# Second cross attention of a Perceiver kernel: key and value pieces made in pairs, their last pass as two 64-row matmuls

## The chip, the cores and the metric

The kernel runs on one core of a Trainium2 chip. The metric is the device time of one execution in microseconds (us). A core has a matrix engine (TensorE, PE in the profile; its weight loads are PEld), a vector engine (DVE), a scalar engine (ACT), GpSimd (POOL) and a sync engine (SP) that issues DMAs. Each engine runs its own instruction stream in order and waits on semaphores for the others. Matmul results land in PSUM banks of 512 float32 columns.

## The reference

Six layers run one after another on x (8 batches, 64 tokens, 256 features). The change touches the fourth only, a cross attention against a context of 1601 positions with 192 features:

```python
q = (jnp.einsum('bld,ed->ble', x, Wq) + bq).reshape(b, l, h, dh)
kv = (jnp.einsum('bmc,ec->bme', y, Wkv) + bkv).reshape(b, m, h, 2 * dh)
k, v = (kv[..., :dh], kv[..., dh:])
att = jax.nn.softmax(jnp.einsum('blhd,bmhd->blmh', q, k) * scale, axis=2)
out = jnp.einsum('blmh,bmhd->blhd', att, v).reshape(b, l, d)
return jnp.einsum('bld,ed->ble', out, Wo) + bo
```

Here b is 8, l is 64, m is 1601, c is 192, h is 16 heads of 16 features.

## The kernel before

All float32 factors are split into a bfloat16 high part and a bfloat16 low part, and products are sums of several bfloat16 passes. The layer is the function `l1x_tiles`.

**Turns.** The main loop has 64 turns, 8 batches times 8 pairs of heads. A turn t computes, for one pair of heads (128 rows, 64 queries of each head), the scores of all keys (L1473, `scores`, into `pS`), their maximum (DVE: L1698 over 1024 columns, then L1702 over the rest), the turned scores less the maximum (L1495, `turned_scores`, into `pE`), the exponentials (ACT L1608 and L1611), their low parts (POOL L1402) and the products with the values (L1509 and L1510, `values`, into `pUF`). The parts of neighbouring turns are interleaved by hand; each engine has its own written list. On DVE a turn ends with the reciprocal of the row sum (L1727) and the scaled output (L1731), which wait for `av_done`, the end of `values(t - 2, 1)` on PE.

**Pieces.** Beside the turns of one batch the keys and values of the next batch are made, in 16 pieces (`PIECES`), two in each turn: eight key pieces of about 400 columns (turns 0 to 3 of a batch) and eight value pieces of one or two chunks of 128 keys with 256 columns each (turns 4 to 7; 2 and 2 chunks, then three times 2 and 1). The batches 1 to 7 are made in this way in turns 0 to 55; batch 0 is made ahead of the loop. A piece is five matmul passes on PE into one bank of `pK` (L1442 for keys, L1451 for values, once for each chunk): three for the first 128 features and two for the last 64, with the contraction's 128 rows filled by both parts of the weights (`wB`), against `c.bh` and against `c.bl`. Then ACT takes the high part out of the bank (L1587, L1591) and counts `kv_hi`, and DVE takes the low part (L1683 for keys, L1688 for values) and counts `kv_lo`. Piece i goes to bank `i % 2`, and PE waits until piece i - 2, which had the same bank, is out:

```python
pe.wait_ge(kv_lo, 1 + max(b * NP + i - ahead, 0))
```

with `ahead` 1 in the loop. So `kv_lo` has to count all pieces up to i - 2.

**Where the pieces stand in a turn.** On PE `beside_piece(t, 0)` stands in the middle of the turn, after `turned_scores(t - 1, 0)` and ahead of the second half of the scores; `beside_piece(t, 1)` stands at the end, after `values(t - 2, 1)` and ahead of `turn_maximum(t)` (L1481) and the next turn's scores. On DVE piece (t - 1, 1) is taken out between the two maxima of turn t, and piece (t, 0) at the end of turn t, after L1731.

Of the kernel before, what the change touches and what calls it, by code (L numbers as in the profile page):

```python
# [13 lines left out]
P = 128  # L14
B, NQ, D = 8, 64, 256
# [3 lines left out]
M, DC = 1601, 192  # L19
# [4 lines left out]
PAIRS = H // 2  # L24
# [1251 lines left out]
def l1x_tiles(nc, m, d, c0, oT):  # L1276
# [3 lines left out]
    T2 = 2 * PAIRS  # L1280
# [4 lines left out]
    with ExitStack() as ctx:  # L1285
        sb, ps, sem = names(nc, ctx)
        hl, split, cast, wh, wl, wB, idb = c0.hl, c0.split, c0.cast, c0.wh, c0.wl, c0.wB, c0.idb
# [18 lines left out]
        pK = ps("x1_pK", [P, 2, BANK])  # L1306
# [17 lines left out]
        KEYS = ((0, 402), (402, 400), (802, 400), (1202, M - 1202))  # L1324
# [6 lines left out]
        rowmask = m.small[:, SMALL["rowmask"]:SMALL["rowmask"] + 64].rearrange("p (a c) -> p a c", a=2)  # L1331
        fold = m.small[:, SMALL["fold"]:SMALL["fold"] + NQ]

        def high_bits(k, chunks):

            return prob[:, k, chunks, :].bitcast(BF16).rearrange("p c (r two) -> p c r two", two=2)[:, :, :, 1]
# [11 lines left out]
        with nc.Block() as block:  # L1348
# [73 lines left out]
            def _(pe):  # L1422
# [3 lines left out]
                def piece(b, par, i, dst, ahead):  # L1426


                    c = hl[par]
                    if i == 0:  # L1430
                        pe.wait_ge(split, 1 + (b + 1) * NSPLIT)
                        pe.wait_ge(cast, 1 + (b + 1) * 4)
                    if i in (6, 15) and b > 0:
                        pe.wait_ge(f_done, 1 + (b - 1) * KC + (i == 15))
                    pe.wait_ge(kv_lo, 1 + max(b * NP + i - ahead, 0))
                    kind, n, x = PIECES[i]
                    if kind == "k":
                        w = slice(P * n, P * n + P)
                        s, z = KEYS[x]
                        for a, (st, mv) in enumerate(((wh[:, 0, w], c.ah), (wh[:, 0, w], c.al), (wl[:, 0, w], c.ah),  # L1440
                                                      (wB[:, w], c.bh), (wB[:, w], c.bl))):
                            mm = pe.matmul(dst[:, 0:z], st, mv[:, s:s + z], start=(a == 0), stop=(a == 4))  # L1442
                    else:
                        w = slice(D, 2 * D)
                        for ch in x:
                            r = min(P, M - P * ch)
                            s = slice(P * ch, P * ch + r)
                            o = dst[0:r, D * (ch - x[0]):D * (ch - x[0]) + D]
                            for a, (st, mv) in enumerate(((c.ah, wh[:, 0, w]), (c.ah, wl[:, 0, w]), (c.al, wh[:, 0, w]),
                                                          (c.bh, wB[:, w]), (c.bl, wB[:, w]))):  # L1450
                                mm = pe.matmul(o, st[:, s], mv, start=(a == 0), stop=(a == 4))  # L1451
                    mm.then_inc(kv_mm, 1)

                def body(b, first, last):
                    k0 = b * PAIRS
# [68 lines left out]
                    def beside_piece(t, half):  # L1524
                        for bb, i in beside(b, t, half):
                            piece(bb, bb % 2, i, pK[:, i % 2, :], 1)
                        if last and t >= PAIRS and (t, half) != (PAIRS, 0):
                            pe.wait_ge(kv_lo, 1 + B * NP)
                            if t == 14 and half == 0:
                                pe.wait_ge(f_done, 1 + (B - 1) * KC)  # L1530
                            if t == T2 + 2 and half == 0:
                                pe.wait_ge(f_done, 1 + (B - 1) * KC + 1)
                            keep_busy(pe, m, pK[:, 0 if 14 <= t < T2 + 2 else 1, :], 7)
# [24 lines left out]
                        if now:  # L1558
                            turn_maximum(t)

                for i in range(4):
                    piece(0, 0, i, RING[i], 4)
                for n in range(KC):
                    for c in range(KC):
                        mm = pe.matmul(pE[:, n, :], m.late["x1_wq"][:, c, P * n:P * n + P], m.xnT[:, c, :], start=(c == 0),
                                       stop=(c == KC - 1))
                    mm.then_inc(q_mm, 1)
                for i in range(4, NP):
                    piece(0, 0, i, RING[i % 5], 4)
                pe.wait_ge(kv_lo, 1 + NP)  # L1570
                pe.wait_ge(qcl_done, 2 * KC)
                bodies(body)
# [2 lines left out]
            def _(act):  # L1575
# [18 lines left out]
                def body(b, first, last):  # L1594
                    k0 = b * PAIRS
                    least = 0 if first else -9

                    def shift(t):
                        act.wait_ge(turned, 1 + k0 + t + 1)
                        act.activation(qs[SHIFT:P, t % PAIRS, bass.ds(b + t // PAIRS, 1), :].rearrange("p o r -> p (o r)"),  # L1600
                                       pN[SHIFT:P, :], ACT.Copy).then_inc(shifted, 1)

                    def exponents(t, part):
                        k = t % 2
                        act.wait_ge(e_mm, 1 + (k0 + t) * 2 + part + 1)
                        if part == 0:
                            act.wait_ge(av_done, 1 + k0 + max(t - 1, least))
                            act.activation(prob[:, k, 0:CUT, :].rearrange("p c r -> p (c r)"), pE[:, :, :].rearrange("p a c -> p (a c)"),  # L1608
                                           ACT.Exp, scale=SCALE).then_inc(exp_done, 1)
                        else:  # L1610
                            act.activation(prob[:, k, CUT:MC, :].rearrange("p c r -> p (c r)"),  # L1611
                                           pE[:, :, :].rearrange("p a c -> p (a c)")[:, 0:P * (MC - CUT)],
                                           ACT.Exp, scale=SCALE).then_inc(exp_done, 1)

                    def beside_piece(t, half):
                        for bb, i in beside(b, t, half):
                            if i == NKP and bb > 0:
# [12 lines left out]
                    def folded(par, n):  # L1630

                        act.wait_ge(f_mm, 1 + (b + par) * KC + n + 1)
                        if b + par + n < B - 1:
                            act.wait_ge(kv_mm, 1 + (b + par + n + 1) * NP + (5 if n else 14))
                        act.activation(oT[:, n, bass.ds((b + par) * NQ, NQ)], pF[n], ACT.Identity,
                                       bias=m.late["x1_bv"][:, n:n + 1]).then_inc(f_done, 1)

                    for t in range(T2 + 3 if last else T2):
                        before = least + 1 <= t <= T2
                        if before:  # L1640
                            shift(t - 1)
                        if t % PAIRS == PAIRS - 1 and t < T2:
                            folded(t // PAIRS, 0)
                        if t >= least + 1:
                            beside_piece(t - 1, 1)
                        casts = (2, 3, 4, 5) if b + t // PAIRS == 0 else (0, 1, 3, 4)
                        if not last and t % PAIRS in casts:
                            n = casts.index(t % PAIRS)
                            next_high(t // PAIRS, n // 2, n % 2)
                        if before:  # L1650
                            exponents(t - 1, 0)
                        if t - 3 >= least and (t - 3) % PAIRS == PAIRS - 1:
                            folded((t - 3) // PAIRS, 1)
                        beside_piece(t, 0)
                        if before:
                            exponents(t - 1, 1)

                act.activation(warm[:, :], parity[:, 0:1], ACT.Exp)
                act.wait_ge(cleared, 1)
# [14 lines left out]
            def _(dve):  # L1674
# [16 lines left out]
                def body(b, first, last):  # L1691
# [12 lines left out]
                    def beside_piece(t, half):  # L1704
                        for bb, i in beside(b, t, half):
                            piece(bb, bb % 2, i, pK[:, i % 2, :])

                    for t in range(T2 + 2 if last else T2):
# [1 line left out]
                        if now:  # L1710
                            maxima(t, 0)
                        if t >= least + 1:
                            beside_piece(t - 1, 1)
                        if now:
                            maxima(t, 1)
                            dve.wait_ge(turned, 1 + k0 + t)
# [7 lines left out]
                        if t - 2 >= least:  # L1724
# [4 lines left out]
                            if p == 0:  # L1729
                                dve.wait_ge(f_mm, 1 + max(b + par - 1, 0) * KC)  # L1730
                            dve.scalar_tensor_tensor(u[:, par % 2, :, p, :], pU[:, 0:64].rearrange("p (a c) -> p a c", a=2),  # L1731
                                                     rinv[:, s:s + 1], rowmask, ALU.mult, ALU.mult).then_inc(u_done, 1)
                        beside_piece(t, 0)

                dve.wait_ge(cleared, 2)
                for i in range(4):
# [729 lines left out]
```

## Time and profile before

| | |
|---|---|
| median of 3 runs | 1036.11 us (1036.08 to 1038.3) |
| the profiled execution | 1036.75 us, its span 1035.0 us |
| PE busy in the span | 959.9 us (93%) |
| DVE / ACT / POOL busy | 629.5 / 561.2 / 651.1 us |
| turns 4 to 55 of the loop | 670.13 to 896.82 us of the span |

The span is what the trace covers; 1.75 us of the execution lie outside it. PE busy is the union of modelled matmul durations: a matmul of 400 columns is shown as 0.33 us, but one starts every 0.17 us, so the rate is read from starts.

### The profile page before, as it was taken

The page shows a single profiled execution, that of the slowest core. Times are in us where ns is not written, and L with a number is a line of the kernel's source. Part 1 is how long each engine was busy: PE and PEld are TensorE (multiplying, and loading weights), DVE is VectorE, ACT ScalarE, POOL GpSimd, SP SyncE. Part 2 cuts the span into 40 slices and gives each one's busy share as a digit, 9 for nine tenths or more (in the row PEclk, how much of TensorE's full clock was granted, in tenths as well). Part 3 has the DMA queues.
Part 4 walks back from the last instruction along what each step waited for, and adds up shares of the span by engine and source line. Part 5 has one row for each costly group of instructions (what it writes and reads, how often), then busy time and mean ns, then how long its engine had stood idle before and what let it go on. Part 6 is the DMA issues. An engine that isn't in the chain of part 4 may idle for free. (4 is left out here: it accounts for less than half of the span.)

```text
span 1035.0 us, 24635 instructions
## 1 busy us (share of the span) xinstructions
PE 959.9 (93%) x9944; PEld 673.7 (65%) x9949; DVE 629.5 (61%) x1344; ACT 561.2 (54%) x790; POOL 651.1 (63%) x384
## 2 busy tenths in 40 slices
PE   5779999999999999999998988699999999999987
PEld 2247776777777777777556655477777767776564
DVE  4734444444444444443477576488888888765676
ACT  4644444444444444443452626577787787642656
POOL 4247877787878787874031845489889988773000
PEclk9999999999999999999999999899999999999999
DMA  9269999999999999885400226655455443202000
GB/s 317 77 112 197 189 188 196 181 196 200 192 196 193 191 193 199 148 148 99 178 2 2 64 65 143 148 131 164 104 136 129 113 103 74 67 2 87 1 2 21
DMA packets 270463, 133.14 MB, mean 129 GB/s; under 512 B 249824, under 2 KB 251376, under 8 KB 269168
## 3 DMA queue, kind: packets, MB, share of 16 engines
q1 hardware_dynamic: 270352, 131.59, 58.7%
q8 instruction: 79, 1.29, 0.5%
q14 instruction: 32, 0.26, 0.1%
HBM read 48.94 MB, written 0.52 MB: 48 GB/s over the span
## 5 line engine op out<-in xcount | busy, mean ns | idle before, releaser
L442 POOL TENSOR_TENSOR pl<-prob,ph 128x1604 bf16<-128x1604 f32 x64 | 206.6, 3227 | 109.7 <-ACT ph L617 109.7
L1402 POOL TENSOR_TENSOR x_low<-x_prob 128x1024 bf16<-128x1024 f32 (+1 forms) x128 | 198.7, 1573 | 59.9 <-ACT x_prob L1608 58.7
L610 ACT ACTIVATE prob<-pS,nmax 128x1604 f32<-128x1604 f32 x64 | 102.3, 1598 | 212.7 <-DVE nmax L669 209.4
L535 PE MATMUL pU<-ctx_nh,pth 128*128 128x192 bf16 (+1 forms) x832 | 204.7, 246 | 3.6 <-DMA ptl<-pl 3.4
L535 PE MATMUL pU<-ctx_nh,ptl 128*128 128x192 bf16 (+1 forms) x832 | 204.5, 246 | 0.0
L535 PE MATMUL pU<-ctx_nl,pth 128*128 128x192 bf16 (+1 forms) x832 | 204.4, 246 | 0.0
L646 DVE TENSOR_REDUCE mx<-pS 128x1 f32<-128x802 f32 x128 | 127.1, 993 | 88.9 <-PE pS L515 51.3
L507 PE MATMUL pS<-ctx_ah,qu 128*128 128x400 bf16 (+1 forms) x512 | 151.8, 338 | 9.5 <-ACT prob L610 6.1
L658 DVE TENSOR_SCALAR u<-pU,rinv 128x192 bf16<-128x192 f32 x64 | 26.7, 418 | 135.1 <-issue 131.1
L617 ACT ACTIVATE ph<-prob 128x1604 bf16<-128x1604 f32 x64 | 98.6, 1540 | 6.2 <-ACT prob L610 0.4
L507 PEld LDWEIGHTS pS<-ctx_ah,qu 128*128 128x128 bf16 x512 | 50.1, 98 | 63.5 <-issue 22.7
L535 PEld LDWEIGHTS pU<-ctx_nh,pth 128*128 128x128 bf16 (+1 forms) x832 | 81.3, 98 | 12.9 <-issue 9.7
L507 PE MATMUL pS<-ctx_al,qu 128*128 128x400 bf16 (+1 forms) x256 | 85.8, 335 | 0.0
L535 PEld LDWEIGHTS pU<-ctx_nl,pth 128*128 128x128 bf16 (+1 forms) x832 | 81.4, 98 | 3.3
L1698 DVE TENSOR_REDUCE x_pS<-x_pS 128x1 f32<-128x1024 f32 x64 | 78.5, 1226 | 7.0 <-PE x_pS L1473 6.8
L535 PEld LDWEIGHTS pU<-ctx_nh,ptl 128*128 128x128 bf16 (+1 forms) x832 | 81.2, 98 | 0.0
L1608 ACT ACTIVATE x_prob<-x_pE 128x1024 f32<-128x1024 f32 x64 | 65.3, 1020 | 27.4 <-PE x_pE L1495 27.3
L1495 PE MATMUL x_pE<-x_qs,x_ks 128*128 128x128 bf16 x832 | 68.2, 220 | 11.6 <-ACT x_prob L1608 10.5
L1702 DVE TENSOR_REDUCE x_negf<-x_pS 128x1 f32<-128x578 f32 x64 | 48.6, 759 | 33.9 <-PE x_pS L1473 33.9
L1509 PEld LDWEIGHTS x_pUF<-x_v,x_prob 128*128 128x128 bf16 (+1 forms) x832 | 55.6, 97 | 20.5 <-DVE x_u L1731 17.6
L1473 PE MATMUL x_pS<-x_ks,x_qs 96*128 96x512 bf16 (+1 forms) x256 | 65.1, 334 | 1.8 <-DVE x_v L1688 1.2
L1509 PE MATMUL x_pUF<-x_v,x_prob 128*128 128x65 bf16 (+1 forms) x832 | 64.1, 191 | 1.1 <-POOL x_low L1402 1.1
(428 smaller groups left out, 2231.7 us busy)
## 6 DMA issues: line engine op xcount, KB each, us to landing
x_ks<-x_kh SPq DMA_DIRECT2D x128, 100.1 KB, 2.2
stN<-in_ctxn SPq DMA_DIRECT2D x24, 288.0 KB, 3.7
x_ks<-x_kl SPq DMA_DIRECT2D x64, 100.1 KB, 2.2
x_stA<-in_ctxT SPq DMA_DIRECT2D x8, 800.5 KB, 5.1
x_stB<-in_ctxT SPq DMA_DIRECT2D x16, 400.2 KB, 5.5
stA<-in_ctxT SPq DMA_DIRECT2D x8, 400.5 KB, 4.4
stA<-in_ctxT SPq DMA_DIRECT2D x8, 400.0 KB, 3.9
stN<-in_ctxn SPq DMA_DIRECT2D x8, 384.0 KB, 3.7
```

What stands on the lines that cost most here:

```text
L442: pool.tensor_tensor(pl[:, k, 0:M0], prob[:, k, :], ph[:, k, 0:M0], ALU.subtract).then_inc(lo_done, 1)
L507: mm = pe.matmul(banks[:, n, 0:w], q, k[:, s:s + w], start=(begins and a == 0), stop=(not begins and a == 2))
L535: mm = pe.matmul(pU[:, 0:DC], pr[0:w, k, n, :], cx[0:w, n, :], start=(n == 0 and a == 0), stop=(n == MC - 1 and a == 2))
L610: act.activation(prob[:, k, :].rearrange("p (n c) -> p n c", n=4), banks[:, :, 0:KW], ACT.Exp, bias=nmax[:, k:k + 1], scale=SCALE, accum_o ...
L617: act.activation(ph[:, k, 0:M0], prob[:, k, :], ACT.Copy).then_inc(hi_done, 1)
L646: dve.tensor_reduce(mx[:, half:half + 1], banks[:, 2 * half:2 * half + 2, 0:KW], AX_XY, ALU.max, negate=True).then_inc(mx_done, 1)
L1402: pool.tensor_tensor(low[:, k, chunks, :], prob[:, k, chunks, :], high_bits(k, chunks), ALU.subtract).then_inc(low_done, 1)
L1473: mm = pe.matmul(pS[:, o:o + w], queries(t)[0:SHIFT], ks[0:SHIFT, p, s:s + w], start=True, stop=True)
L1495: mm = pe.matmul(pE[:, n // 4 % 2, P * (n % 4):P * (n % 4) + P], ks[:, p, P * n:P * n + P], queries(t), start=True, stop=True)
L1509: pe.matmul(pU, high_bits(k, slice(n, n + 1))[0:w, 0, :], v[0:w, n, p, 0:65], start=(n == 0), stop=False)
L1608: act.activation(prob[:, k, 0:CUT, :].rearrange("p c r -> p (c r)"), pE[:, :, :].rearrange("p a c -> p (a c)"), ACT.Exp, scale=SCALE).then ...
L1698: dve.tensor_reduce(pS[:, SPOT:SPOT + 1], pS[:, BANK:3 * BANK], AX_X, ALU.max).then_inc(mx_done, 1)
```

## The change

A piece now issues four passes; the pass against `c.bl` is left out of it. After the second piece of a pair a new function `low_features` adds this pass for both pieces: for each a matmul with a contraction of 64 rows, the first piece from rows 0 to 63, the second from rows 64 to 127, in alternation, into the two banks. These matmuls have the high part of the weights alone (`wh`), so the product of both low parts is no longer added. `kv_mm`, for which ACT waits, is counted in `low_features` for both pieces. ACT and DVE take pieces out at the same two places of their lists as before, but now piece (t - 1, 0) at the first and piece (t - 1, 1) at the second. PE's wait on `kv_lo` is unchanged.

```diff
                         for a, (st, mv) in enumerate(((wh[:, 0, w], c.ah), (wh[:, 0, w], c.al), (wl[:, 0, w], c.ah),
-                                                      (wB[:, w], c.bh), (wB[:, w], c.bl))):
-                            mm = pe.matmul(dst[:, 0:z], st, mv[:, s:s + z], start=(a == 0), stop=(a == 4))
+                                                      (wB[:, w], c.bh))):
+                            pe.matmul(dst[:, 0:z], st, mv[:, s:s + z], start=(a == 0), stop=False)
...
-                    mm.then_inc(kv_mm, 1)
+                def low_features(par, i, banks):
+                    lo, kind = hl[par].bl, PIECES[i][0]
+                    if kind == "k":
+                        for k, r in enumerate(ROWS):
+                            _, n, x = PIECES[i + k]
+                            s, z = KEYS[x]
+                            pe.matmul(banks[k][:, 0:z], wh[r, 1, P * n:P * n + P], lo[r, s:s + z], start=False,
+                                      stop=True).then_inc(kv_mm, 1)
+                    else:
+                        chunks = [PIECES[i + k][2] for k in range(2)]
+                        order = [(0, 0), (1, 0)] if len(chunks[0]) == 1 else [(0, 0), (0, 1), (1, 0)]
+                        if len(chunks[1]) == 2:
+                            order = [(0, 0), (1, 0), (0, 1), (1, 1)]
+                        for k, a in order:
+                            ch = chunks[k][a]
+                            s = slice(P * ch, min(P * ch + P, M))
+                            mm = pe.matmul(banks[k][0:s.stop - s.start, D * a:D * a + D], lo[ROWS[k], s], wh[ROWS[k], 1, D:2 * D],
+                                           start=False, stop=(a == len(chunks[k]) - 1))
+                            if a == len(chunks[k]) - 1:
+                                mm.then_inc(kv_mm, 1)
...
                             piece(bb, bb % 2, i, pK[:, i % 2, :], 1)
+                            if half == 1:
+                                low_features(bb % 2, i - 1, (pK[:, 0, :], pK[:, 1, :]))
...
                         if t >= least + 1:
-                            beside_piece(t - 1, 1)
+                            beside_piece(t - 1, 0)
                         if now:
                             maxima(t, 1)
...
-                        beside_piece(t, 0)
+                        if t >= least + 1:
+                            beside_piece(t - 1, 1)
```

ACT's list changes in the same way, and `folded` of an odd half moves one turn later. The 16 pieces ahead of the loop are paired too (`two_pieces`).

DVE's list, one turn with key pieces of the last batch made in the loop. The first row of each block is the first maximum (`x_pS`), `x_kl` is a key piece being taken out, and its column count names it: 402, 400, 400, 399 are pieces 0, 1, 2, 3 of a group of four. Before, from the first maximum of a turn to that of the next:

```order
L1698 TENSOR_REDUCE x_pS<-x_pS 128x1
L1683 SCALAR_TENSOR_TENSOR x_kl<-x_pK,w_x_bk,x_kh 128x399
L1702 TENSOR_REDUCE x_negf<-x_pS 128x1
L1720 CAST x_neg<-x_negf 128x1
L1722 TENSOR_SCALAR x_neg<-x_neg,x_negf 128x1
L1727 RECIPROCAL x_rinv<-x_pUF 128x1
L1731 SCALAR_TENSOR_TENSOR x_u<-x_pUF,x_rinv,small 128x2x32
L1683 SCALAR_TENSOR_TENSOR x_kl<-x_pK,w_x_bk,x_kh 128x402
```

In the changed kernel, the same turn:

```order
L1733 TENSOR_REDUCE x_pS<-x_pS 128x1
L1718 SCALAR_TENSOR_TENSOR x_kl<-x_pK,w_x_bk,x_kh 128x400
L1737 TENSOR_REDUCE x_negf<-x_pS 128x1
L1755 CAST x_neg<-x_negf 128x1
L1757 TENSOR_SCALAR x_neg<-x_neg,x_negf 128x1
L1762 RECIPROCAL x_rinv<-x_pUF 128x1
L1766 SCALAR_TENSOR_TENSOR x_u<-x_pUF,x_rinv,small 128x2x32
L1718 SCALAR_TENSOR_TENSOR x_kl<-x_pK,w_x_bk,x_kh 128x399
```

The places are the same; each piece stands one place later. The piece of 402 columns, made in the middle of this turn, was taken out at its end; now the one of 399 columns, made at the end of the turn before, is taken out there.

PE's list, the end of a turn with the second key piece of a pair, from after `values` to the next scores. Before:

```order
L1442 MATMUL x_pK<-x_ctx_ah,x_wh 128x399
L1442 MATMUL x_pK<-x_ctx_al,x_wh 128x399
L1442 MATMUL x_pK<-x_ctx_ah,x_wl 128x399
L1442 MATMUL x_pK<-x_ctx_bh,x_wB 128x399
L1442 MATMUL x_pK<-x_ctx_bl,x_wB 128x399
L1481 MATMUL x_pE<-x_idb,x_neg 128x128
L1473 MATMUL x_pS<-x_ks,x_qs 128x512 x2
```

In the changed kernel:

```order
L1444 MATMUL x_pK<-x_ctx_ah,x_wh 128x399
L1444 MATMUL x_pK<-x_ctx_al,x_wh 128x399
L1444 MATMUL x_pK<-x_ctx_ah,x_wl 128x399
L1444 MATMUL x_pK<-x_ctx_bh,x_wB 128x399
L1463 MATMUL x_pK<-x_ctx_bl,x_wh 128x400
L1463 MATMUL x_pK<-x_ctx_bl,x_wh 128x399
L1505 MATMUL x_pE<-x_idb,x_neg 128x128
L1497 MATMUL x_pS<-x_ks,x_qs 128x512 x2
```

The fifth pass of this piece became two 64-row matmuls (L1463), one for the piece of the middle of the turn and one for this piece; the piece in the middle has four passes and nothing in place of the fifth.

## Rows read from the trace of the kernel before

**Rows 1.** The page, busy time of each engine in the whole span.
```profile
PE 959.9 (93%) x9944; PEld 673.7 (65%) x9949; DVE 629.5 (61%) x1344; ACT 561.2 (54%) x790; POOL 651.1 (63%) x384
```

**Rows 2.** Windows, turns 0-2 and 4-55: length, busy PE, PEld, DVE, ACT, POOL; clock, DMA.
```profile
642.80:664.88 22.08, 12.32 (x103) 6.80 (x102) 10.15 (x20) 8.34 (x15) 6.88 (x5) 0.81 0.79 190
...
670.13:896.82 226.69, 220.64 (x3044) 165.92 (x3041) 191.06 (x417) 173.85 (x296) 201.62 (x140) 1.00 0.46 115
```

**Rows 3.** Groups on DVE, turns 4 to 55: busy, mean ns, idle before, its releaser.
```profile
L1698 DVE TENSOR_REDUCE x_pS<-x_pS 128x1 f32<-128x1024 f32 x52 | 63.7, 1225 | 0.2
L1702 DVE TENSOR_REDUCE x_negf<-x_pS 128x1 f32<-128x578 f32 x52 | 39.5, 759 | 26.2 <-PE x_pS L1473 26.2
```

**Rows 4.** Timeline of a turn with key pieces: start, us, engine, line, operation.
```profile
793.01 1.22 DVE L1698 TENSOR_REDUCE x_pS<-x_pS 128x1 f32<-128x1024 f32 x1
...
793.59 0.33 PE L1442 MATMUL x_pK<-x_ctx_ah,x_wh 128*128 128x402 bf16 x1
...
793.75 0.33 PE L1442 MATMUL x_pK<-x_ctx_al,x_wh 128*128 128x402 bf16 x1
...
794.88 0.76 DVE L1702 TENSOR_REDUCE x_negf<-x_pS 128x1 f32<-128x578 f32 x1 [0.33 <-PE x_pS L1473]
...
795.43 0.33 PE L1442 MATMUL x_pK<-x_ctx_ah,x_wh 128*128 128x400 bf16 x1
...
795.94 0.22 DVE L1722 TENSOR_SCALAR x_neg<-x_neg,x_negf 128x1 bf16<-128x1 bf16 x1
...
796.28 0.22 PE L1481 MATMUL x_pE<-x_idb,x_neg 128*128 128x128 bf16 x1
...
796.46 0.63 DVE L1683 SCALAR_TENSOR_TENSOR x_kl<-x_pK,w_x_bk,x_kh 128x402 bf16<-128x402 f32 x1
...
797.01 1.22 DVE L1698 TENSOR_REDUCE x_pS<-x_pS 128x1 f32<-128x1024 f32 x1
```

**Rows 5.** Timeline of a turn with value pieces of two chunks, same columns.
```profile
810.16 1.23 DVE L1698 TENSOR_REDUCE x_pS<-x_pS 128x1 f32<-128x1024 f32 x1
...
811.01 0.27 PE L1451 MATMUL x_pK<-x_wh,x_ctx_ah 128*128 128x256 bf16 x1
...
811.30 0.63 DVE L1683 SCALAR_TENSOR_TENSOR x_kl<-x_pK,w_x_bk,x_kh 128x399 bf16<-128x399 f32 x1
...
812.10 0.41 PE L1473 MATMUL x_pS<-x_ks,x_qs 96*128 96x512 bf16 x2
...
812.55 0.76 DVE L1702 TENSOR_REDUCE x_negf<-x_pS 128x1 f32<-128x578 f32 x1 [0.62 <-PE x_pS L1473]
...
814.13 0.68 DVE L1688 TENSOR_TENSOR x_v<-x_pK,x_v 128x512 bf16<-128x512 f32 x1
```

**Rows 6.** Timeline of PE in the first cross attention: pairs of 64-row matmuls (64*128).
```profile
204.48 0.33 PE L507 MATMUL pS<-ctx_ah,qu 128*128 128x400 bf16 x1
204.75 0.34 PE L515 MATMUL pS<-ctx_bh,qu 64*128 64x400 bf16 x2
...
205.60 0.34 PE L515 MATMUL pS<-ctx_bh,quBl 64*128 64x400 bf16 x2
205.87 0.34 PE L507 MATMUL pS<-ctx_ah,qu 128*128 128x400 bf16 x1
```

**Rows 7.** Windows of PE alone: length, busy, granted clock, DMA.
```profile
546.00:548.00 2.00, 0.67 (x44) 1.00 0.00 0
548.00:550.00 2.00, 0.81 (x41) 1.00 0.00 0
550.00:552.00 2.00, 2.00 (x41) 0.71 0.03 8
```

**Rows 8.** Windows of all engines, columns as in rows 2.
```profile
610.00:620.00 10.00, 6.98 (x61) 5.28 (x58) 7.21 (x23) 2.21 (x3) 0.00 (x0) 1.00 0.13 29
```

**Rows 9.** Timeline of PE in turn 2, at the lower clock (granted 0.50).
```profile
663.01 0.54 PE L1442 MATMUL x_pK<-x_ctx_bh,x_wB 128*128 128x400 bf16 x1
663.34 0.54 PE L1442 MATMUL x_pK<-x_ctx_bl,x_wB 128*128 128x400 bf16 x1
```

More of the change, by code:

```diff
@@ L1332, in l1x_tiles @@
         fold = m.small[:, SMALL["fold"]:SMALL["fold"] + NQ]
+        ROWS = (slice(0, 64), slice(64, 128))
         def high_bits(k, chunks):
@@ L1449, in piece @@
                             for a, (st, mv) in enumerate(((c.ah, wh[:, 0, w]), (c.ah, wl[:, 0, w]), (c.al, wh[:, 0, w]),
-                                                          (c.bh, wB[:, w]), (c.bl, wB[:, w]))):
-                                mm = pe.matmul(o, st[:, s], mv, start=(a == 0), stop=(a == 4))
-                    mm.then_inc(kv_mm, 1)
+                                                          (c.bh, wB[:, w]))):
+                                pe.matmul(o, st[:, s], mv, start=(a == 0 and ch == x[0]), stop=False)
+                def low_features(par, i, banks):
[18 more added lines that the diff above has]
+                                mm.then_inc(kv_mm, 1)
                 def body(b, first, last):
@@ L1559, in body, with two_pieces @@
                             turn_maximum(t)
-                for i in range(4):
-                    piece(0, 0, i, RING[i], 4)
+                def two_pieces(i):
+                    for k in range(2):
+                        piece(0, 0, i + k, RING[(i + k) % 5], 4)
+                    low_features(0, i, (RING[i % 5], RING[(i + 1) % 5]))
+                for i in (0, 2):
+                    two_pieces(i)
                 for n in range(KC):
@@ L1567, in _ @@
                     mm.then_inc(q_mm, 1)
-                for i in range(4, NP):
-                    piece(0, 0, i, RING[i % 5], 4)
+                for i in range(4, NP, 2):
+                    two_pieces(i)
                 pe.wait_ge(kv_lo, 1 + NP)
@@ L1643, in body @@
                             folded(t // PAIRS, 0)
+                        if t - 4 >= least and (t - 4) % PAIRS == PAIRS - 1:
+                            folded((t - 4) // PAIRS, 1)
                         if t >= least + 1:
-                            beside_piece(t - 1, 1)
+                            beside_piece(t - 1, 0)
                         casts = (2, 3, 4, 5) if b + t // PAIRS == 0 else (0, 1, 3, 4)
@@ L1651, in body @@
                             exponents(t - 1, 0)
-                        if t - 3 >= least and (t - 3) % PAIRS == PAIRS - 1:
-                            folded((t - 3) // PAIRS, 1)
-                        beside_piece(t, 0)
+                        if t >= least + 1:
+                            beside_piece(t - 1, 1)
                         if before:
                             exponents(t - 1, 1)
+                        if last and t == T2 + 2:
+                            folded((t - 3) // PAIRS, 1)
                 act.activation(warm[:, :], parity[:, 0:1], ACT.Exp)
@@ L1712, in body @@
                         if t >= least + 1:
-                            beside_piece(t - 1, 1)
+                            beside_piece(t - 1, 0)
                         if now:
@@ L1732, in body @@
                                                      rinv[:, s:s + 1], rowmask, ALU.mult, ALU.mult).then_inc(u_done, 1)
-                        beside_piece(t, 0)
+                        if t >= least + 1:
+                            beside_piece(t - 1, 1)
                 dve.wait_ge(cleared, 2)
```

## The prediction

> **What bounds the kernel now.** I read the page first. PE is busy for 93% of the span and every other engine for under two thirds [rows 1], so PE is the first suspect. A share of the span says nothing about one stage, so next the windows. The pieces that the change touches are made in turns 0 to 55. In turns 4 to 55 PE is busy 220.6 of 226.7 us at full granted clock, 97%, with DVE at 84% and POOL at 89% [rows 2]. The 52 first maxima in that stretch [rows 3] give the length of a turn, 226.69 / 52 = 4.36 us. Turns 0 to 2 are different: PE is busy for only 12.3 of 22.1 us, with the DMA engines at 0.79 [rows 2]; what a turn costs more there can disappear in that stall.
>
> PE at 97% looks like a loop in which a removed matmul is pure gain. But DVE is close behind: nearly its only idle time is the 26.2 us ahead of the second maximum, half a microsecond a turn [rows 3]. So the change has to be judged as a loop of two engines that hand banks to each other, and the timeline of one turn must say when each hand-over happens.
>
> **What the change does to that loop.** PE may begin a piece only when DVE has taken out the piece two earlier, from the same bank. Before, a piece made in the middle of turn t leaves at the end of turn t, and PE wants its bank in the middle of t + 1; a piece made at the end of t leaves between the maxima of t + 1, and PE wants the bank at the end of t + 1. Either way about half a turn is spare. In the changed kernel the first piece of a pair is complete only at the end of turn t and leaves between the maxima of t + 1, and the second leaves at the end of t + 1. PE's positions and its wait have not moved. Both spare halves are gone, and both waits are read from rows.
>
> *Middle of the turn.* PE comes to the piece 0.58 us after DVE began its first maximum (793.01, 793.59) [rows 4]. DVE needs that maximum and the piece after it, from 810.16 to 811.30 + 0.63: 1.77 us [rows 5]. With 0.10 us for the hand-over (DVE ended at 796.16, PE's matmul began at 796.28) [rows 4] PE starts at 1.87 us instead of 0.58, a wait of 1.29 us.
>
> *End of the turn.* PE comes to the second piece 0.55 us after the second maximum began (794.88, 795.43); DVE has a piece out at 796.46 + 0.63 = 797.09, 2.21 us after it [rows 4]. That is a wait of 1.76 us with the hand-over. It cannot shrink below the reciprocal, the scaled output and the piece, for these follow `av_done`, which PE itself gives just ahead of this wait. Behind the waiting piece on PE stand `turn_maximum` and the next scores, so DVE, once done, waits for PE in turn. Neither engine works ahead for the other any more: they alternate.
>
> **The new turn, as one closed chain.** From first maximum to first maximum, a turn with key pieces:
>
> - DVE's first maximum and a piece: 1.77 us; hand-over 0.10.
> - PE from the start of the middle piece to DVE's second maximum: 794.88 - 793.59 = 1.29 us with five passes [rows 4]. One pass is 0.17 (793.59, 793.75) [rows 4], so 1.12 with four.
> - DVE from the second maximum to the piece being out: 2.21; hand-over 0.10.
> - PE from the start of the last piece to DVE's next first maximum: 797.01 - 795.43 = 1.58 us with five passes [rows 4]. Now four, and the two 64-row matmuls.
>
> What the two cost together is in the first cross attention: pairs of 64-row matmuls of 400 columns follow one another at 0.17 us (five pairs in 205.60 - 204.75 = 0.85), so two run side by side in the time of one pass. Into such a group and out of it the step is 0.27 us instead of 0.17 (204.48 to 204.75, 205.60 to 205.87) [rows 6]: 0.10 each way, 0.20 for the change's one group a turn. So the last part is 1.58 + 0.20 = 1.78. The Trainium skill, TensorEngine Tiling (Array Packing), section Key Properties, says that tiles run in parallel but that a change of the tiling mode drains TensorE; the trace agrees with both halves. By the parallelism alone the turn would be 0.20 us shorter.
>
> Sum: 1.77 + 0.10 + 1.12 + 2.21 + 0.10 + 1.78 = 7.08 us.
>
> Value turns go by the same chain. A chunk's pass takes 0.109 us (ten from 811.01 to 812.10), and a piece of 512 columns leaves in 0.68 instead of 0.63 [rows 5]; one of 256, about 0.22 sooner than one of 400, I estimate at 0.41 by extending those. Middle: 0.45 beside the passes (1.29 less five of 0.168) + 8 x 0.109 = 1.32. End: 0.74 beside the passes, + 0.20, + ten slots (1.09) in the turn with 2 and 2 chunks, or four passes and two slots (0.65) in those with 2 and 1, where the three 64-row matmuls fill two slots. First (2 and 2): 1.82 + 0.10 + 1.32 + 2.26 + 0.10 + 2.03 = 7.63. The other three: 1.82 + 0.10 + 1.32 + 1.99 + 0.10 + 1.59 = 6.92. Eight turns: 4 x 7.08 + 7.63 + 3 x 6.92 = 56.7, or 7.09 a turn. That is 2.73 us more than 4.36.
>
> Are other engines late then? ACT has the pieces at the same two places and is behind neither hand-over: its part of the first maximum's time ends before DVE's. POOL's 3.9 us of work a turn (201.6 / 52) fit into 7.1 easily [rows 2]. The DMAs of the keys get more time.
>
> Turns 3 to 55 are 53: 53 x 2.73 = 144.7. Turn 0 has no wait, and what turns 1 and 2 lose before the stall is swallowed by it; after it one end-of-turn wait is left, about 1.3 us. The 16 pieces ahead of the loop have a ring of five banks and lose about 1.2 us of passes (4 x 0.17 + 5 x 0.109), but their last two now leave one after the other, and the DMA-bound stall stands behind them: I take 0, bounds -1.2 and +0.6. Everything after turn 55 has no pieces. Together +146. Against the profiled execution, 1036.75 us, of which the span is 1035.0, that is 1183; this execution lies 0.6 above the median of the runs, which gives **1182 us**.
>
> **Bounds.** If the mode switches hide, and hand-overs cost 0.05, the turn is 0.3 us shorter: -16, 1166. A further 0.3 a turn, if DVE's parts overlap better than in these turns, gives 1150. If a wait on both engines costs 0.2 more than the rows show: +11, 1193.
>
> **Rivals.**
>
> *The clock falls.* PE's busy share in the loop drops to about 4.2 / 7.09 = 59%. In the trace it was busy 37% for 4 us (0.67 and 0.81 of 2) and then granted 0.71 [rows 7], but kept the full clock over 10 us at 70% [rows 8]. The new loop lies between, nearer the latter. At the lower level, 1.2 GHz, a pass of 400 columns is 0.33 us (663.01, 663.34) [rows 9]: nine slots on the chain cost 9 x 0.165 = 1.5 us, the scores of 1100 columns another 0.4 to 0.5. If half the turns ran so: 53 x 2.0 / 2 = +53, 1235; all of them, 1288. The Trainium skill, TensorE: Matmul & The Clock Gate, section "A second HAM failure mode: psum-queue depth-cycling", tells of short idles between matmul groups that make the clock swing; that is this loop's shape.
>
> *Only one wait is paid.* If DVE gives the middle bank back before PE is there, the turn is 7.09 - 1.29 = 5.80, and 53 x 1.44 = +76: 1112. For it: nothing but that value turns differ. Against it: the maximum alone takes 1.22 us [rows 3], twice PE's 0.58.
>
> *The other side: the waits stay covered and only passes go.* In eight turns four slots of 0.167 and five of 0.109 go, 1.21 us, over seven batches 8.5: 1028, faster. It decides if DVE's two hand-backs come within 0.15 us of PE's arrival, as they do before; with the mode switches paid, 56 x 0.20 = 11.2 us, it would be +2.7, 1039 and no difference. For it speaks PE's 97%; against it the order of both lists, in which the piece that PE waits for stands behind `av_done`.
>
> **Chances.** Forecast 0.76, clock 0.12, one wait 0.06, covered waits 0.04 (faster), covered with switches paid 0.02. This kernel's runs tell a difference from 0.3%, 3 us, on. The forecast's own range is 1150 to 1200; half of the clock's case lies below 1245. Range 1145 to 1240. Faster 0.04, same 0.02, slower 0.94.
>
> **What would show it.** First maxima in turns 4 to 55 some 7.1 us apart; on PE an idle of about 1.3 us ahead of the middle piece and 1.8 ahead of the last one, both ended by DVE's piece; DVE idle over 1 us ahead of each maximum; the two 64-row matmuls at one start, with 0.1 us lost on each side; granted clock 1.00. It is wrong if PE reaches a piece later than I read, because something else delays it, or if the clock moves.

## The result and the profile after

The changed kernel takes 1198.5 us (median of 4 runs, 1196.7 to 1200.36), the kernel before 1036.96 us in the same comparison. The ratio is 1.156, 95% interval 1.154 to 1.158: the change costs 161.5 us. Forecast were 1182 us and a range of 1145 to 1240.

The page of the changed kernel, busy time of the engines, against [rows 1]; then its windows over turns 0 to 3 and turns 4 to 55, columns as in [rows 2]:

```profile
PE 987.8 (82%) x9949; PEld 675.3 (56%) x9949; DVE 634.2 (53%) x1344; ACT 560.7 (47%) x790; POOL 653.2 (54%) x384
```

```profile
648.24:680.06 31.82, 18.80 (x157) 9.99 (x156) 13.60 (x27) 11.60 (x20) 11.71 (x8) 0.81 0.58 142
680.06:1060.00 379.94, 244.30 (x3052) 168.48 (x3049) 195.47 (x417) 173.35 (x296) 202.56 (x138) 0.95 0.27 69
```

The work of DVE, ACT and GpSimd is unchanged; the time around it is not. Turns 4 to 55 took 226.7 us and take 379.7 (first maxima at 680.06 and 1059.73): 7.30 us a turn instead of 4.36, and this is 153.0 of the 163.6 us by which the span grew. Turns 0 to 3 add 4.5 us, the layers after the loop and its last turns 0.7. The other 5.4 us lie ahead of the first turn. They can't be the change's as a whole: 4.4 us of them are there before the first changed instruction (the first key piece starts at 627.94, before at 623.52), and over all profiled kernels of this study the first maximum of turn 0 stands anywhere from 639.5 to 648.3 us.

The page's groups of the two maxima, whose idle time was 7.0 and 33.9 us before over all 64 turns:

```profile
L1733 DVE TENSOR_REDUCE x_pS<-x_pS 128x1 f32<-128x1024 f32 x64 | 78.9, 1233 | 114.7 <-PE x_pS L1497 114.7
...
L1737 DVE TENSOR_REDUCE x_negf<-x_pS 128x1 f32<-128x578 f32 x64 | 48.6, 759 | 86.4 <-PE x_pS L1497 86.4
```

The list of waits for the stretch from 720 to 1040 us gives the other side, PE waiting for DVE (who waited for whom, total us, times, longest):

```profile
DVE x_pS L1733 <- PE x_pS L1497: 85.2, 44, 3.0
DVE x_negf L1737 <- PE x_pS L1497: 63.5, 44, 2.2
...
PE x_pK L1444 <- DVE x_kl L1718: 40.3, 29, 1.9
...
PE x_pK L1453 <- DVE x_v L1723: 30.4, 25, 1.8
```

Each engine waits for the other, twice a turn. The timeline of one turn with key pieces, the counterpart of [rows 4] (start, us, engine, line, operation, idle before):

```profile
892.80 1.23 DVE L1733 TENSOR_REDUCE x_pS<-x_pS 128x1 f32<-128x1024 f32 x1 [1.82 <-PE x_pS L1497]
...
893.04 0.61 PE L1519 MATMUL x_pE<-x_qs,x_ks 128*128 128x128 bf16 x8
...
893.94 0.63 DVE L1718 SCALAR_TENSOR_TENSOR x_kl<-x_pK,w_x_bk,x_kh 128x402 bf16<-128x402 f32 x1
...
894.62 0.34 PE L1444 MATMUL x_pK<-x_ctx_ah,x_wh 128*128 128x400 bf16 x1 [0.97 <-DVE x_kl L1718]
...
895.76 0.76 DVE L1737 TENSOR_REDUCE x_negf<-x_pS 128x1 f32<-128x578 f32 x1 [1.19 <-PE x_pS L1497]
...
897.34 0.63 DVE L1718 SCALAR_TENSOR_TENSOR x_kl<-x_pK,w_x_bk,x_kh 128x400 bf16<-128x400 f32 x1
...
898.02 0.34 PE L1444 MATMUL x_pK<-x_ctx_ah,x_wh 128*128 128x399 bf16 x1 [1.75 <-DVE x_kl L1718]
...
898.54 0.33 PE L1444 MATMUL x_pK<-x_ctx_bh,x_wB 128*128 128x399 bf16 x1
...
898.80 0.34 PE L1463 MATMUL x_pK<-x_ctx_bl,x_wh 64*128 64x400 bf16 x2
...
899.08 0.23 PE L1505 MATMUL x_pE<-x_idb,x_neg 128*128 128x128 bf16 x1
...
899.78 1.23 DVE L1733 TENSOR_REDUCE x_pS<-x_pS 128x1 f32<-128x1024 f32 x1 [1.82 <-PE x_pS L1497]
```

Read it as a ball passed to and fro. DVE takes a piece out until 894.57, PE starts the next at 894.62. PE ends the scores, DVE's second maximum starts at 895.76. DVE has the other piece out at 897.97, PE starts at 898.02. From first to first maximum it is 6.98 us, where the forecast's chain gave 7.08; each of the two hand-overs takes 0.05 us, not 0.10. The two 64-row matmuls start together (one row, x2). The step from the last full pass to them is 0.26 us and the step from them to the next matmul 0.28, instead of 0.17 each, so the pair costs the slot of one pass and 0.20 us more.

### The profile page after: what moved, and what is told of

It reads as the page before. It is cut to its first block and busy times, and to the rows that moved or that the text cites. A ratio compares the mean times of both kernels' runs of the same rounds, so it can differ in the third digit from the quotient of the medians.

```text
span 1198.6 us, 24640 instructions
## 1 busy us (share of the span) xinstructions
PE 987.8 (82%) x9949; PEld 675.3 (56%) x9949; DVE 634.2 (53%) x1344; ACT 560.7 (47%) x790; POOL 653.2 (54%) x384
## 3 DMA queue, kind: packets, MB, share of 16 engines
q8 instruction: 79, 1.29, 0.5%
## 5 line engine op out<-in xcount | busy, mean ns | idle before, releaser
L1632 ACT ACTIVATE x_qs<-x_pE 32x128 bf16<-32x128 bf16 x64 | 17.3, 270 | 153.2 <-PE x_pE L1505 153.2
L1519 PE MATMUL x_pE<-x_qs,x_ks 128*128 128x128 bf16 x832 | 72.7, 230 | 6.2 <-ACT x_prob L1640 5.7
L1453 PE MATMUL x_pK<-x_wh,x_ctx_ah 128*128 128x256 bf16 (+1 forms) x95 | 26.7, 281 | 61.8 <-DVE x_v L1723 43.4
L1444 PE MATMUL x_pK<-x_ctx_ah,x_wh 128*128 128x400 bf16 (+2 forms) x60 | 21.4, 357 | 65.5 <-DVE x_kl L1718 48.7
```

Source lines behind the costliest of these rows:

```text
L1519: mm = pe.matmul(pE[:, n // 4 % 2, P * (n % 4):P * (n % 4) + P], ks[:, p, P * n:P * n + P], queries(t), start=True, stop=True)
```

## The experiments

Ratios below are to the kernel before, with 95% intervals; "turn" is the mean of turns 4 to 55 of the profiled execution, 4.36 us before and 7.30 in the changed kernel. In some runs the granted clock falls in a few of these turns, and such turns are longer. Where it matters the mean at full clock is given too: for each of the eight places in a batch the mean of its turns with a granted clock of 1.00, then the mean of the eight. It is 7.16 us in the changed kernel, where 35 of the 52 turns ran so.

**The order alone.** The changed kernel with full pieces:

```diff
-                                                      (wB[:, w], c.bh))):
-                            pe.matmul(dst[:, 0:z], st, mv[:, s:s + z], start=(a == 0), stop=False)
+                                                      (wB[:, w], c.bh), (wB[:, w], c.bl))):
+                            mm = pe.matmul(dst[:, 0:z], st, mv[:, s:s + z], start=(a == 0), stop=(a == 4))
...
+                    mm.then_inc(kv_mm, 1)
...
-                            if half == 1:
-                                low_features(bb % 2, i - 1, (pK[:, 0, :], pK[:, 1, :]))
```

> The changed kernel without its new matmuls: every piece has its five full passes again and is counted at once, but ACT and DVE take the pieces out at the later places. Theory (the order is the cost): DVE's part and PE's part of the turn alternate as before, 1.77 + 0.10 + 1.29 (five passes) + 2.21 + 0.10 + 1.58 = 7.05 us a turn, practically the changed kernel's 7.1 to 7.2; time 1190 to 1202. Rival (the 64-row matmuls and their mode switches are the cost): the time returns to near 1036.

Measured: 1192.46 us, ratio 1.149 (1.147 to 1.151), turn 7.21 (7.10 at full clock). Without one 64-row matmul nearly the whole loss is there, so it comes from where the pieces are taken out. In this run's timeline PE again waits 0.97 and 1.75 us for DVE:

```profile
887.11 1.23 DVE L1731 TENSOR_REDUCE x_pS<-x_pS 128x1 f32<-128x1024 f32 x1 [1.60 <-PE x_pS L1498]
...
888.93 0.34 PE L1444 MATMUL x_pK<-x_ctx_ah,x_wh 128*128 128x400 bf16 x1 [0.97 <-DVE x_kl L1716]
...
892.50 0.34 PE L1444 MATMUL x_pK<-x_ctx_ah,x_wh 128*128 128x399 bf16 x1 [1.75 <-DVE x_kl L1716]
```

**The order without the low pass.** Four passes a piece, the rest as in the run above:

```diff
-                                low_features(bb % 2, i - 1, (pK[:, 0, :], pK[:, 1, :]))
...
+                    mm.then_inc(kv_mm, 1)
```

> The changed kernel's order with four passes a piece and no 64-row matmuls at all; the product of the features' low parts is left out. It prices the pair of 64-row matmuls with its two mode switches inside the alternating loop. Theory: each turn is shorter by one pass slot and two switches, 0.17 + 0.20 = 0.37 us, about 20 us in all, 1178. Rival (the switches cost nothing, the pair hides): 0.17 a turn, 9 us, 1189. Rival (they are the main cost): below 1060.

Measured: 1169.56 us, ratio 1.127 (1.125 to 1.129), turn 6.82. The turn is 0.48 us shorter, more than the 0.37 of the theory. At full clock it is 6.75 against 7.16, 0.41 shorter; the other 0.07 is clock, which fell in fewer turns here (6 of 52 instead of 17). In a loop where nothing overlaps, the group of 64-row matmuls is paid in full.

**Only the wait in the middle.** The changed kernel, with both pieces taken out between DVE's maxima (ACT alike):

```diff
                         if t >= least + 1:
                             beside_piece(t - 1, 0)
+                            beside_piece(t - 1, 1)
                         if now:
                             maxima(t, 1)
...
-                        if t >= least + 1:
-                            beside_piece(t - 1, 1)
```

> The changed kernel, but ACT and DVE take out both pieces of a pair at the first place, DVE between the two maxima, where it idles over 1 us. The bank wanted at the end of the turn is then free long before. Theory: the wait at the end of the turn vanishes, that in the middle stays: 2.96 (first to second maximum) + 0.55 + 1.78 = 5.3 us, with the folds 5.4, so 1.8 us a turn less, 96 us, 1100 to 1110. Rival (the wait moves to the middle, as DVE has twice the work between its maxima): 0.6 us of the gain is lost, 1135.

Measured: 1090.39 us, ratio 1.051 (1.049 to 1.053), turn 5.35. Two moved lines give back two thirds of the loss. The wait at the end of the turn is gone and the one in the middle stays:

```profile
870.76 1.23 DVE L1732 TENSOR_REDUCE x_pS<-x_pS 128x1 f32<-128x1024 f32 x1 [0.44 <-PE x_pS L1497]
...
871.90 1.17 DVE L1717 SCALAR_TENSOR_TENSOR x_kl<-x_pK,w_x_bk,x_kh 128x402 bf16<-128x402 f32 x2
...
872.59 0.34 PE L1444 MATMUL x_pK<-x_ctx_ah,x_wh 128*128 128x400 bf16 x1 [0.97 <-DVE x_kl L1717]
...
874.08 0.33 PE L1444 MATMUL x_pK<-x_ctx_ah,x_wh 128*128 128x399 bf16 x1
```

The turn was forecast at 5.4. The total is lower than expected mostly because I took the 1.8 us a turn from the forecast 7.1, while the changed kernel stands at 7.3. The clock stayed at 1.00 in all turns of this run.

**Only the wait at the end.** The kernel before, DVE alone edited:

```diff
-                        if t >= least + 1:
-                            beside_piece(t - 1, 1)
                         if now:
                             maxima(t, 1)
...
+                        if t >= least + 1:
+                            beside_piece(t - 1, 1)
                         beside_piece(t, 0)
```

> The kernel before with one edit: ACT as before, but DVE takes the piece made at the end of turn t out at the end of turn t + 1, just ahead of the piece made in the middle. So only the wait at the end of the turn is there. Theory: 1.87 from the first to the second maximum as in the kernel before, 2.21 to the bank's release, 0.10, and 1.58 to the next first maximum: 5.76 us, with folds 5.8 to 5.9; 53 turns x 1.45 = +77, about 1113, and together with the run that has only the middle wait the two losses add up to the changed kernel's. Rival (the end wait is hidden by the middle one or the reverse): the sum is far from it.

Measured: 1125.26 us, ratio 1.086 (1.081 to 1.090), turn 6.02, 12 us over the expectation. At full clock the turn is 5.90, as expected, and about half of the 12 us are turns in which the clock fell. The middle piece starts without idle time, the last one behind DVE:

```profile
869.60 0.27 PE L1451 MATMUL x_pK<-x_wh,x_ctx_ah 128*128 128x256 bf16 x1
...
872.72 1.28 DVE L1688 TENSOR_TENSOR x_v<-x_pK,x_v 128x512 bf16<-128x512 f32 x2
...
873.46 0.28 PE L1451 MATMUL x_pK<-x_wh,x_ctx_ah 128*128 128x256 bf16 x1 [1.81 <-DVE x_v L1688]
```

The middle wait alone cost 53 us, the end wait alone 89: 142 together, against 161 with both. So they add up roughly; neither hides the other. That they add up to less is not explained, and the clock is not the reason: at full clock the turns are 0.98 and 1.54 us over the 4.36 with one wait, and 2.80 with both, so 0.28 a turn stay open.

**What a removed pass is worth.** The kernel before with four passes a piece, the fifth left out:

```diff
-                                                      (wB[:, w], c.bh), (wB[:, w], c.bl))):
+                                                      (wB[:, w], c.bh))):
```

> The kernel before with the fifth pass left out of every piece (the product with the low parts of the last 64 features is missing): the most that pairing could ever give, as it halves this pass. Theory (PE at 97% is the bound): 8 x 0.167 + 13 x 0.109 = 2.75 us in 8 turns, 19 us over seven batches, 1017. Rival (DVE sets the second half of the turn, where second maximum to next first maximum took 2.14 us with DVE never idle): only the middle pieces pay back, 10 us, 1026.

Measured: 1031.39 us, ratio 0.994 (0.992 to 0.996), turn 4.31. Even with the whole pass gone, for both pieces and with no switch, 6 us are gained, 2.5 of them in turns 4 to 55. Both expectations had too large a gain. The window over turns 4 to 55 of this run:

```profile
667.94:892.09 224.15, 214.84 (x2902) 151.18 (x2903) 191.91 (x418) 174.14 (x296) 201.14 (x140) 0.99 0.46 117
```

By starts the passes left out are 2.75 us in eight turns, about 18 in 52, yet PE's busy time fell by 5.8 us only, and it still reads 96%. So PE's 97% in [rows 2] did not mean that PE was the bound: a matmul shown as 0.33 us in a slot of 0.17 covers idle time behind it, and this is counted as busy. Per turn the engines are shown busy for 4.24 us (PE), 3.88 (GpSimd), 3.67 (DVE) and 3.34 (ACT) [rows 2]. GpSimd was the first suspect for the floor; in six turns of eight it works without a pause, 3.10 + 1.20 us with 0.03 of overlap, about 4.23:

```profile
799.24 1.20 POOL L1264 TENSOR_TENSOR x_ctx_al<-x_stA,x_ctx_ah 128x534 bf16<-128x534 f32 x1
800.40 3.10 POOL L1402 TENSOR_TENSOR x_low<-x_prob 128x1024 bf16<-128x1024 f32 x2
803.47 1.20 POOL L1264 TENSOR_TENSOR x_ctx_al<-x_stA,x_ctx_ah 128x534 bf16<-128x534 f32 x1
```

**GpSimd relieved as well.** Four passes a piece, and the low parts of the next contexts are made for 8 columns of 534 only:

```diff
-    s = slice(THIRD * third, min(THIRD * third + THIRD, M))
+    s = slice(THIRD * third, THIRD * third + 8 if short else min(THIRD * third + THIRD, M))
...
-                            low_context(pool, c0, b + par + 2, hl[par], s)
+                            low_context(pool, c0, b + par + 2, hl[par], s, True)
...
-                                                      (wB[:, w], c.bh), (wB[:, w], c.bl))):
+                                                      (wB[:, w], c.bh))):
```

> The kernel before with four passes a piece and with GpSimd's splitting of the next contexts cut to 8 columns of 534, so most of their low parts are left out and stay those of older batches. Four passes alone gave 0.994 of the time before. Theory (GpSimd's 3.10 + 1.20 us in six of eight turns is the floor that kept a removed pass from paying): with 1.1 us off GpSimd's turn, the loop falls to PE's and DVE's 4.0 us or less, 15 to 20 us in all, 1018 to 1023. Rival (ACT or the chain between DVE and PE is the floor): stays near 1031.

Measured: 1028.67 us, ratio 0.992 (0.990 to 0.995), turn 4.27. The interval overlaps that of the run before it, and the theory falls. GpSimd's busy time in 180 us fell from 164.0 to 136.2 and nothing followed. What remains in this run's list of waits, for the same 180 us, is a ring: `turned_scores` on PE behind ACT's exponentials, these behind PE, `turn_maximum` behind DVE, `values` behind DVE's scaled output.

```profile
PEld x_pE L1495 <- ACT x_prob L1608: 15.2, 38, 0.6
...
PEld x_pUF L1509 <- DVE x_u L1731: 14.1, 34, 0.5
PEld x_pE L1481 <- DVE x_neg L1722: 12.3, 31, 0.5
```

These are candidates; no run took them apart, and what sets the 4.3 us stays open.

**The 64-row form by itself.** The kernel before, its fifth pass narrowed to 64 rows, unpaired; the product of the two low parts is left out:

```diff
+                    rr = slice(64 * (i % 2), 64 * (i % 2) + 64)
...
-                                                      (wB[:, w], c.bh), (wB[:, w], c.bl))):
+                                                      (wB[:, w], c.bh), (wh[rr, 1, w], c.bl[rr]))):
```

> The kernel before, in its own order, with the fifth pass of each piece (each chunk for values) as one 64-row matmul alone, rows 0 to 63 in even pieces and 64 to 127 in odd ones. Nothing is paired, so this shows what going into the 64-row form and out of it costs in a loop with no waits on banks. In eight turns there are 8 + 13 = 21 such groups at 0.20 us, 4.2 us. Theory (PE has almost no slack): up to 29 us over seven batches, 1055 to 1067. Rival (the price is hidden as GpSimd's 4.3 us a turn sets the pace in six of eight turns): under 10 us.

Measured: 1056.26 us, ratio 1.018 (1.014 to 1.022), turn 4.72. The same columns, half the rows, and 20 us more. The step in and the step out, 0.27 us each instead of 0.17:

```profile
805.41 0.33 PE L1443 MATMUL x_pK<-x_ctx_bh,x_wB 128*128 128x402 bf16 x1
805.68 0.34 PE L1443 MATMUL x_pK<-x_ctx_bl,x_wh 64*128 64x402 bf16 x1
805.95 0.42 PE L1474 MATMUL x_pS<-x_ks,x_qs 96*128 96x512 bf16 x2
```

0.36 us a turn of the 0.52 that 21 groups in eight turns would cost show; the rest was slack. For the change this settles the balance on PE: pairing saves 0.17 us in a key turn and pays 0.20 for it. The 0.20 was in [rows 6] already. The Trainium skill, TensorEngine Tiling (Array Packing), section Key Properties, says that a change of tiling mode drains TensorE; this run agrees, with 0.10 us for each switch.

**The clock.** The changed kernel with matmuls on constants in PE's waits:

```diff
                         for bb, i in beside(b, t, half):
+                            keep_busy(pe, m, pS[:, 2 * BANK:3 * BANK] if half else pS[:, 0:BANK], 12 if half else 5)
                             piece(bb, bb % 2, i, pK[:, i % 2, :], 1)
```

> The changed kernel with matmuls on constants in the two waits of PE, 5 in the middle one and 12 at the end, of 0.11 us each, into banks of the scores that are free there; less than either wait. It asks what the fall of the granted clock costs. Theory: the clock stays at 1.00 in the loop and the mean turn goes from 7.30 to about 7.15, 8 us less, 1190. Rival (the clock's dips lie in the waits and cost nothing): 1198. If the matmuls delay PE's pieces the turn is longer.

Measured: 1208.43 us, ratio 1.166 (1.163 to 1.170), turn 7.49. Slower, because of two turns in eight: the third and the seventh of a batch took 8.08 and 9.46 us. There a small folding matmul stands ahead of the piece and waits for the same bank, so the constants ran behind the wait. At full clock the two turns are 8.08 and 8.68 us, against 7.53 and 7.37 in the changed kernel: 0.55 and 1.31 more, which is 5 and 12 constants of 0.11 us. In three of the seventh turns the clock fell besides, as in the second row here (PE alone: length, busy, granted clock, DMA); they took 10.15 to 10.30 us, and this lifts the mean to 9.46:

```profile
752.96:761.64 8.68, 6.57 (x87) 1.00 0.36 120
812.08:822.38 10.30, 8.19 (x86) 0.83 0.31 100
```

The other six turns were shorter or equal. So once more with the constants ahead of the fold:

```diff
+                        if beside(b, t, 0):
+                            keep_busy(pe, m, pS[:, 0:BANK], 5)
                         if least <= t - 3 and (t - 3) % PAIRS == PAIRS - 1:
                             fold_rows((t - 3) // PAIRS, 1)
...
+                        if beside(b, t, 1):
+                            keep_busy(pe, m, pS[:, 2 * BANK:3 * BANK], 12)
                         if t % PAIRS == 6 and t < T2:
                             fold_rows(t // PAIRS, 0)
```

> As the run with filled waits, but the matmuls on constants stand ahead of the small folding matmuls too, which in two of eight turns wait at the same place for the same bank; behind them the constants had delayed the piece. Theory: in all turns the constants now lie inside the waits, the clock stays at 1.00, and the mean turn is 7.15 instead of 7.30, 8 us less than the changed kernel: 1188 to 1192. Rival (the clock's dips cost nothing): 1198 as the changed kernel.

Measured: 1188.79 us, ratio 1.147 (1.143 to 1.150), turn 7.17. The window over the loop shows full clock where the changed kernel had 0.95:

```profile
679.00:1050.00 371.00, 325.88 (x3907) 233.66 (x3904) 194.94 (x416) 171.16 (x293) 201.52 (x138) 1.00 0.28 71
```

PE had 17 matmuls more in each turn and the kernel became 10 us faster than the changed one. 7.0 us of that are in turns 4 to 55, and these are what the clock's dips cost there: the turns of this run, place by place, are as long as the changed kernel's at full clock (7.16 on average in both). Of the rest 3.1 us lie ahead of turn 0, where the kernels scatter by more than that, and no run ties them to the clock.

**The pair side by side.** From the run with both pieces out early, on PE the middle piece moved to the end too:

```diff
                         if before:
                             turned_scores(t - 1, 0)
...
-                        beside_piece(t, 0)
...
                             values(t - 2, 1)
...
+                        beside_piece(t, 0)
                         beside_piece(t, 1)
```

(`fold_rows` of the odd half moves with it.)

> The changed kernel with both pieces taken out between DVE's maxima and, on PE, the middle piece moved to just ahead of the last one, behind the second half of the scores and the values. Then PE reaches the first bank about 2.4 us after the first maximum began, and it is free at 1.87; the second maximum needs no piece ahead of it and can begin when DVE is ready, at 2.4. Theory: no wait on a bank is left; the turn is about 2.4 to 2.5 us to the middle piece, 0.67 and 1.8: 4.9 to 5.0, so 1065 to 1073, faster than with both waits (1198) or the middle one alone (1090), and still slower than the kernel before, whose turn has its pieces spread. Rival (waits on banks only move): no better than 1090.

Measured: 1102.27 us, ratio 1.062 (1.058 to 1.067), turn 5.50. The theory fell: no wait of a piece on its bank is left in its list of waits, yet it is 12 us slower than with the middle wait, 8 of them in turns 4 to 55. PE now waits for ACT:

```profile
874.72 1.01 ACT L1640 ACTIVATE x_prob<-x_pE 128x1024 f32<-128x1024 f32 x1
...
875.79 0.45 PE L1519 MATMUL x_pE<-x_qs,x_ks 128*128 128x128 bf16 x5 [0.95 <-ACT x_prob L1640]
```

The piece in the middle of the turn had stood between the two parts of `turned_scores` and covered ACT's first exponential. No version that beats the kernel before came out of these runs. By the run with four passes a version with pairing had some 3 us to win, half of what a whole pass is worth (an estimate from its 6 us). A third bank for the pieces, which would keep the lead of each engine, was not tried.

## Why the prediction was right, and where it was short

*The two waits.* Right in place and mechanism, shown by the order alone (1192) and by taking each wait alone (1090, 1125). The end wait was read as 1.76 and is shown as 1.75, the middle one as 1.29 and 0.97. These are not the same measure: the profile counts idle time only from the modelled end of the last matmul, here `turned_scores`, 893.04 + 0.61 = 893.65, while I had counted from where the piece could have started. By the starts of the matmuls ahead of them (an estimate) the two waits are about 1.14 and 1.90 us, so the match of the end wait is luck. Neither wait enters the sum, which ran over the closed chain, and that chain came out at 6.98 for the forecast 7.08, with each part within 0.02 us but the hand-overs, 0.05 instead of 0.10 each. Their 0.10 had been read from another hand-over, 796.16 to 796.28 [rows 4].

*The new matmuls.* One pass slot and 0.20 us, right; both sizes are in the timeline after.

*The mean turn.* Forecast 7.09, measured 7.30, 11 us over 52 turns. Two terms were missed. (The sum for value turns also let the pieces leave in the turn that makes them; they leave one turn later. Over eight turns this comes to the same.)

The first is the fold. The folding matmuls in the third and the seventh turn of a batch (two in the program, x4 in the row) were taken as hidden, and were not even named. They wait for the same bank, then run between the wait and the piece, on the chain:

```profile
900.92 0.62 DVE L1718 SCALAR_TENSOR_TENSOR x_kl<-x_pK,w_x_bk,x_kh 128x400 bf16<-128x400 f32 x1
...
901.69 0.63 PE L1544 MATMUL x_pK<-small,x_u 128*128 128x64 f32 x4 [1.06 <-DVE x_kl L1718]
902.16 0.33 PE L1444 MATMUL x_pK<-x_ctx_ah,x_wh 128*128 128x402 bf16 x1
```

0.47 us in two of eight turns is 0.12 a turn, 6 us. It is what those two turns are over the forecast at full clock: 7.53 for 7.08, and 7.37 for 6.92.

The second is the clock. I gave its fall a chance of 0.12 as a rival of its own, at 1235. It happened, but small. Its sign, a granted clock of 1.00, did not come: in turns 4 to 55 the clock dropped eleven times for a few microseconds, from 848 us on once in every eight turns, as here in the windows of PE alone (length, busy, granted clock, DMA):

```profile
904.00:906.00 2.00, 0.45 (x3) 1.00 0.00 0
906.00:908.00 2.00, 2.00 (x24) 0.72 0.47 107
908.00:910.00 2.00, 1.57 (x15) 0.50 0.71 169
910.00:912.00 2.00, 1.50 (x20) 0.92 0.16 35
```

A turn at the same place of two batches, at full clock and with such a dip:

```profile
790.49:797.55 7.06, 4.25 (x61) 1.00 0.52 120
907.55:915.01 7.46, 5.28 (x62) 0.81 0.45 104
```

The mean at full clock is 7.16, so the dips cost 0.14 us a turn, 7 us over 52 turns; filling the waits removed them, and as much. So the clock should have been a term of the likeliest case, not another case. The Trainium skill, TensorE: Matmul & The Clock Gate, section "A second HAM failure mode: psum-queue depth-cycling", says that short idles between groups of matmuls make the clock swing; this trace agrees, with 0.50 granted (1.2 GHz) in between, and a mean of 0.95 in the loop.

Together 0.26 for a gap of 0.21; the other six turns of eight at full clock are 0.33 us in all under the forecast, 0.04 a turn, which fits the shorter hand-overs. So two missed terms were in part set off by one that was sized too large. Outside turns 4 to 55 nearly all that is left of the difference to the forecast is the 5.4 us ahead of the loop, where I had 0 with a bound of 0.6; 4.4 of them are ahead of any changed instruction, the 1.0 behind it is not explained.

*The rivals.* That the waits stay covered, or that one does, was refuted. What the first assumed about the gain, 8.5 us for passes removed at full rate, was too high as well: removing more than twice as many passes gave 6. There the prediction's reading of PE as nearly the bound failed; it did not matter for the time because the waits outweighed it.

*What stays open:* why the two waits cost 161 us together and 142 one by one, and what sets the turn of the kernel before at 4.3 us.

## What to carry to other kernels

With two banks, holding the first of a pair until the second is done takes away the lead that each engine had on the other; before pairing anything, write down for each bank when its reader ends and when its writer wants it again. If that difference turns negative on both sides, the loop's time is the sum of both engines' parts, and should be added up as one closed chain with every small instruction that stands behind a wait. And an engine at 97% in a balanced loop is no promise: here a fifth of each piece's passes removed outright brought 0.6%.

## What was not expected of the hardware

A kernel with 17 more matmuls a turn was faster than the one without them (1188.8 and 1198.5 us, 7 us of it in turns 4 to 55), as the granted clock in these turns went from 0.95 to 1.00. A matmul of 64 rows among matmuls of 128 rows cost more than one of 128 rows with the same columns: 1056 against 1037 us, by 0.10 us on entering and 0.10 on leaving the form.
